# A tuned fused layer (gated cross-attention and a LoRA-routed feed-forward) on one core: new orders of the engines' work, an unrolled program, and the weight preparation behind the first guard scores

### Which function is being tuned?

```python
# x, context: (128, 64, 128) float32; 16 heads of 8; 8 experts of rank 4; hidden 512
q = (_layernorm(x) @ Wq + bq).reshape(B, Tq, H, D)
kv = (context @ Wkv + bkv).reshape(B, Tk, 2, H, D)
attn = softmax(einsum('bqhd,bkhd->bhqk', q, kv[:, :, 0]) * D ** -0.5)
x = x + tanh(g_xattn) * (einsum('bhqk,bkhd->bqhd', attn, kv[:, :, 1]).reshape(B, Tq, C) @ Wo + bo)

h = _layernorm(x)
top1 = argmax(softmax(h @ gate_W.T + gate_b))
base = h @ wi_W.T + wi_b
out = 0
for i in range(8):                       # the expert of each token adds its own LoRA to the shared layer
    inter = relu(base + (h @ lora_A[i].T) @ lora_B[i].T)
    out = out + (top1 == i)[..., None] * (inter @ wo_W.T + wo_b)
x = x + tanh(g_ffn) * out
```

### Which lines change?

Every engine gets a new order of its steps in a body (body d now runs as "now" = d for d from 2 to 14), a list of its own for what were the first four bodies (head) and the last two (tail), and no loop: all bodies are written out, with constant addresses. Loads go out in another order, on other queues, and are counted by four semaphores in place of two. The weights are turned and scaled in steps between those of groups 0 and 1, each with its own semaphore, and each first user waits for its own; the guard scores of group 0 wait for none of them. The bodies of ScalarE (shown), VectorE and GpSimd are re-ordered in the same manner as TensorE's.

```diff
-LAST_LORA = 0
-
-
-def run_bodies(engine, body, prepare=None):
-
-    body(Body(0, -2))
-    if prepare is not None:
-        prepare()
-    for n in range(-2 + 1, 4):
-        body(Body(0, n))
-    with engine.Fori(4 // 4, 4 // 4 + 2) as k:
-        for r in range(4):
-            body(Body(2 * k, r))
-    for n in range(12, 17):
-        body(Body(0, n))
+LAST_LORA = 2
+FIRST_BODY, LAST_BODY = 2, 14
...
+            load_x(group(0))
+            load_c(group(0))
+            load_x(group(1))
+            load_c(group(1))
+            for dst, src in attn_weights:
+                sp.dma_start(dst, src).then_inc(attn_loaded, 16)
+            for dst, src in ffn_weights:
+                sp.dma_start(dst, src, allow_slow_non_contiguous=True).then_inc(ffn_loaded, 16)
...
         @block.scalar
         def _(act):
+            for dst, src in bias_loads:
+                act.dma_start(dst, src).then_inc(bias_loaded, 16)
             for dst, src in front_act:
                 act.dma_start(dst, src).then_inc(front_loaded, 16)
-
-            for dst, src in late_act:
-                act.dma_start(dst, src).then_inc(late_loaded, 16)
 
...
+            def body(d):
+                ahead2 = group(d + 2)
+                ahead = group(d + 1)
+                now = group(d)
+                behind = group(d - 1)
+                copy_cT(ahead2, bank[3])
+                exps(now, 2)
+                q_half(ahead, bank[0])
+                q_by_head(ahead, 2, bank[0])
+                exps(now, 3)
+                q_by_head(ahead, 3, bank[0])
+                q_by_head(ahead, 0, bank[0])
+                q_by_head(ahead, 1, bank[0], True)
+                copy_laT(behind, bank[0])
+                relu(behind, 0, bank[3])
+                relu(behind, 3, bank[2])
+                relu(behind, 1, bank[0])
+                relu(behind, 2, bank[3])
+                ln1_apply(ahead2)
+                ln2_apply(now)
+                copy_mT(ahead, bank[2])
+                k_bias(ahead2, bank[0])
+                copy_x2nT(now, bank[1])
+                exps(ahead, 0)
+                v_spread(ahead2, bank[3])
+                exps(ahead, 1)
+                copy_xnT(ahead2, bank[1])
...
             def guard_scores(i, m, users):
-                if isinstance(i.n, int) and i.n == 0 and m == 0:
-                    pe.wait_ge(w_ready_act, 3)
-                    pe.wait_ge(w_ready_dve, 5)
                 if m == 0:
                     pe.wait_ge(q16_ready, i.n + 1)
...
+            def turn_biases(ps, users):
+                pe.wait_ge(bias_loaded, ALL_BIAS)
+                evacuated(users)
+                pe.transpose(ps[:, 0:3 + NF], biasrows[:, :], ident[0:3 + NF, 0:3 + NF]).then_inc(bias_done, 1)
+
+            def turn_wi(ps, users):
+                pe.wait_ge(ffn_loaded, ALL_FFN)
+                evacuated(users)
+                for f in range(NF):
+                    last = pe.transpose(ps[:, f * P:(f + 1) * P], wirows[:, f, :], ident[:, :])
+                last.then_inc(wiT_done, 1)
+
...
+            def turn_gate(ps, users):
+                pe.wait_ge(ffn_loaded, ALL_FFN)
+                pe.wait_ge(attn_loaded, ALL_ATTN)
+                pe.wait_ge(bvw_ready, 1)
+                evacuated(users)
+                pe.transpose(ps[:, 0:E + ER], gaterows[:, :], ident[0:E + ER, 0:E + ER])
+                pe.matmul(ps[:, P:P + C], bvw[:, :], wonat[:, :], start=True, stop=True).then_inc(gateT_done, 1)
+
+            def turn_lora(ps, users):
+                pe.wait_ge(brows_ready, 1)
+                evacuated(users)
+                for f in range(NF):
+                    last = pe.transpose(ps[:, f * P:(f + 1) * P], brows[:, f].rearrange("p n e -> p (n e)"), ident[:, :])
+                last.then_inc(lora_done, 1)
+
+            pe.wait_ge(idents_made, 3)
+
+            def head():
+                transpose_c(group(0), bank[3], ())
+                turn_biases(bank[3], [(cT_copied, group(0))])
+                project_v(group(0), bank[0], ())
+                project_k(group(0), bank[2], ())
+                transpose_x(group(0), bank[1], ())
+                transpose_c(group(1), bank[2], [(kT_ready, group(0))])
+                project_q(group(0), bank[1], [(xnT_copied, group(0))])
+                guard_scores(group(0), 0, ())
+                guard_scores(group(0), 1, [(max_ready[0], group(0))])
+                project_k(group(1), bank[0], [(vb_ready, group(0))])
+                transpose_x(group(1), bank[3], [(bias_ready, group(0))])
+                project_v(group(1), bank[2], [(cT_copied, group(1))])
+                guard_transpose(group(0), bank[3], [(xnT_copied, group(1))])
+                turn_gate(bank[0], [(kT_ready, group(1))])
+                scores(group(0), 0, [(max_ready[1], group(0))])
+                transpose_c(group(2), bank[1], [(q16_ready, qm_ready, group(0))])
+                project_q(group(1), bank[2], [(vb_ready, group(1))])
+                scores(group(0), 1, [(exps_done[0], group(0))])
+                products(group(0), 0, bank[3], [(mT_copied, group(0))])
+                scores(group(0), 2, [(exps_done[1], group(0))])
+                products(group(0), 1, bank[0], [(gatew_ready, bos_ready, group(0))])
+                scores(group(0), 3, [(exps_done[2], group(0))])
...
             def body(d):
-                ahead2 = d.group(-2)
-                ahead = d.group(-1)
-                now = d.group(0)
-                behind = d.group(1)
+                ahead2 = group(d + 2)
+                ahead = group(d + 1)
+                now = group(d)
+                behind = group(d - 1)
+                transpose_x(ahead, bank[1], [(logits_ready, behind)])
+                transpose_c(ahead2, bank[3], [(vb_ready, ahead)])
                 scores(now, 2, [(exps_done[1], now)])
-                products(now, 0, bank[1], [(x2nT_copied, behind), (kT_ready, ahead), (vb_ready, now)])
-                products(now, 1, bank[2], [(xnT_copied, ahead), (relu_done[0], d.group(2)), (x1_ready, behind)])
+                project_q(ahead, bank[0], [(kT_ready, ahead)])
+                products(now, 1, bank[1], [(xnT_copied, ahead)])
                 scores(now, 3, [(exps_done[2], now)])
-                products(now, 2, bank[0], [(logits_ready, behind), (mT_copied, now)])
-                project_v(ahead, bank[1], [(o_ready[0], now), (kT_ready, ahead)])
-                products(now, 3, bank[2], [(o_ready[1], now)])
+                products(now, 2, bank[3], [(cT_copied, ahead2), (vb_ready, ahead)])
+                project_o(now, 0, bank[1], [(o_ready[1], now)])
+                project_o(now, 1, bank[1])
+                products(now, 3, bank[2], [(o_ready[0], now)])
                 guard_scores(ahead, 0, [(exps_done[3], now)])
-                transpose_c(ahead2, bank[0], [(o_ready[2], now), (cT_copied, ahead)])
-                up_base(behind, 2, bank[1], [(vb_ready, ahead), (o_ready[0], now), (x2nT_copied, behind)])
-                transpose_la(behind, bank[3], [(qm_ready, ahead), (out_ready, d.group(2))])
-                up_base(behind, 3, bank[0], [(cT_copied, ahead2), (o_ready[2], now), (logits_ready, behind)])
-                project_o(now, 0, bank[2], [(o_ready[3], now)])
-                project_o(now, 1, bank[2])
-                project_o(now, 2, bank[2])
-                project_o(now, 3, bank[2])
-                up_lora(behind, 2, bank[1])
-                up_lora(behind, 3, bank[0])
-                up_base(behind, 1, bank[3], [(laT_copied, behind)])
-                up_lora(behind, 1, bank[3])
-                up_base(behind, 0, bank[2], [(x1_ready, now), (relu_done[0], d.group(2))])
-                up_lora(behind, 0, bank[2])
+                project_o(now, 2, bank[1])
+                up_base(behind, 0, bank[3], [(o_ready[2], now)])
+                transpose_la(behind, bank[0], [(q16_ready, qm_ready, ahead)])
+                up_base(behind, 3, bank[2], [(o_ready[3], now)])
+                project_o(now, 3, bank[1])
+                up_lora(behind, 0, bank[3])
+                up_lora(behind, 3, bank[2])
+                up_base(behind, 1, bank[0], [(laT_copied, behind)])
+                up_lora(behind, 1, bank[0])
+                up_base(behind, 2, bank[3], [(relu_done[0], behind)])
+                up_lora(behind, 2, bank[3])
                 guard_scores(ahead, 1, [(max_ready[0], ahead)])
-                project_k(ahead2, bank[1], [(relu_done[2], behind), (vb_ready, ahead)])
-                down(behind, 0, bank[3], [(relu_done[1], behind)])
+                project_k(ahead2, bank[0], [(relu_done[1], behind)])
+                down(behind, 0, bank[3], [(relu_done[2], behind)])
                 down(behind, 1, bank[3])
-                guard_transpose(ahead, bank[0], [(relu_done[3], behind), (cT_copied, ahead2), (o_ready[2], now)])
                 down(behind, 2, bank[3])
```

(268 more changed lines are left out.)

343 lines of the change are left out of this document (251 added, 92 removed).

### What did one profiled run look like?

How to read it: one execution, slowest core, us unless ns; L and a number is a source line. 1 busy time by engine, 2 the same in 40 slices (tenths; PEclk the granted TensorE clock), 3 DMA queues, 4 the chain that set the end, 5 groups by cost and what they waited for, 6 DMA issues and landing times.

```text
span 430.2 us, 18712 instructions
## 1 busy us (share of the span) xinstructions
PE 386.1 (90%) x8016; PEld 277.4 (64%) x8016; DVE 308.5 (72%) x734; ACT 293.5 (68%) x537; POOL 84.5 (20%) x108
## 2 busy tenths in 40 slices
PE   2847689999998999999997999999999999999875
PEld 1515466777676676857675686777677676858554
DVE  5265778696968788786866779696978878685630
ACT  3356587787777877777773777687777777766422
POOL 5022030312213131303113130221313131202110
PEclk9969989999999999999996999999999999999989
DMA  7311001010201010010101101010101000000000
GB/s 175 42 37 40 28 16 38 27 52 12 59 11 54 27 53 27 27 51 28 53 3 53 27 27 50 27 52 3 52 26 53 2 27 4 27 2 28 3 24 26
DMA packets 31773, 14.79 MB, mean 34 GB/s; under 512 B 5791, under 2 KB 31566, under 8 KB 31694
## 3 DMA queue, kind: packets, MB, share of 16 engines
q1 hardware_dynamic: 30734, 12.89, 10.9%
q10 hardware_dynamic: 960, 0.72, 0.5%
HBM read 9.41 MB, written 4.19 MB: 32 GB/s over the span
## 4 chain that ended last, share of the span: by engine, by line
PE 82%; DVE 7%; issue 5%; SPq 2%; ACT 2%; DMA 1%; DVEq 0%; ACTq 0%
PE bank L953 14%; PE bank L938 13%; PE bank L891 7%; PE bank L896 7%; PE s_ps L877 7%; PE bank L822 4%; PE bank L831 4%; PE s_ps L870 3%; PE bank L943 3%; PE bank L921 3%; PE bank L904 3%; PE bank L816 3%; PE s_ps L848 2%; PE bank L913 2%; PE bank L809 2%
## 5 line engine op out<-in xcount | busy, mean ns | idle before, releaser
L512 ACT ACTIVATE pf<-s_ps 128x512 f32<-128x512 f32 x128 | 69.5, 595 | 31.9 <-PE s_ps L877 29.5
L637 DVE TENSOR_REDUCE mx<-s_ps 128x32 bf16<-128x2048 f32 x32 | 73.4, 2293 | 7.7 <-PE s_ps L848 7.7
L387 POOL TENSOR_TENSOR rstd<-var,half_power 128x4 f32<-128x4 f32 x32 | 32.5, 1017 | 231.2 <-DVE var L606 231.2
L644 DVE RECIPROCAL linv<-bank 128x128 f32<-128x128 f32 x64 | 60.9, 952 | 13.6 <-PE bank L896 13.1
L953 PEld LDWEIGHTS bank<-wot,hid 128*128 128x128 f32 x512 | 61.7, 192 | 10.1 <-ACT hid L533 7.2
L938 PE MATMUL bank<-x2nT,wit 128*128 128x512 f32 x128 | 67.7, 611 | 0.0
L953 PE MATMUL bank<-wot,hid 128*128 128x128 f32 x512 | 65.5, 277 | 2.2 <-ACT hid L533 2.2
L896 PE MATMUL bank<-pf,ones 128*32 128x128 f32 x1024 | 46.8, 278 | 7.8 <-issue 7.8
L630 DVE TENSOR_SCALAR km<-kT,masks 128x512 f16<-128x512 f32 x64 | 26.8, 482 | 34.4 <-ACT kT L486 34.4
L533 ACT ACTIVATE hid<-bank,biasc 128x512 f32<-128x512 f32 x64 | 42.2, 685 | 11.6 <-PE bank L943 10.9
L477 ACT ACTIVATE qm<-bank,bqm,masks 128x512 f32<-128x512 f32 x64 | 48.0, 782 | 0.4
(11 more groups left out here) (99 smaller groups left out, 573.9 us busy)
## 6 DMA issues: line engine op xcount, KB each, us to landing
xt<-in_x SPq DMA_DIRECT2D x16, 256.0 KB, 2.7
ct<-in_ctx SPq DMA_DIRECT2D x16, 256.0 KB, 2.8
out<-ot SPq DMA_DIRECT2D x16, 256.0 KB, 2.3
wirows<-in_L_ffn_wi_W ACTq DMA_DIRECT2D x1, 256.0 KB
worows<-in_L_ffn_wo_W ACTq DMA_DIRECT2D x1, 256.0 KB
wkv<-in_L_xattn_Wkv ACTq DMA_DIRECT2D x1, 128.0 KB
wq<-in_L_xattn_Wq ACTq DMA_DIRECT2D x1, 64.0 KB
wonat<-in_L_xattn_Wo SPq DMA_DIRECT2D x1, 64.0 KB
```

Of the source, the lines that this page charges most:

```text
L387: pool.tensor_tensor(to[:, :], var[:, :], half_power[:, :], ALU.pow).then_inc(done, 1)
L512: act.activation(pf[:, p, :, b].rearrange("k g j q -> k g (j q)"), s_ps[:, :, b * J * S:(b + 1) * J * S], ACT.Exp, scale=SCALE).then_inc(( ...
L637: dve.tensor_reduce(mx[:, :, :].rearrange("q j (g r) -> q g r j", g=GH)[:, :, 2 * m:2 * m + 2, :], s_ps[:, :, :].rearrange("q g (r j k) -> ...
L644: dve.reciprocal(linv[:, p, :], ps[:, P:2 * P]).then_inc(linv_ready[p], 1)
```

### What were the times without the change?

| what | value |
|---|---|
| time, median of 3 runs | 430.41 us (430.05 to 432.04) |
| profiled execution, its own time | 432.09 us |
| span of the profiled execution | 430.2 us |
| TensorE (PE) busy | 386.1 us (90%) |
| VectorE (DVE) busy | 308.5 us (72%) |
| ScalarE (ACT) busy | 293.5 us (68%) |
| GpSimd (POOL) busy | 84.5 us (20%) |
| TensorE's weight loads (PEld) | 277.4 us (64%), overlapping its matmuls |

### Faster or slower?

Faster: a run takes 6.5% less time than it did.

The kernel after takes 403.58 us (median of 4 runs, 401.99 to 405.18) against 431.23 us beside it: 27.65 us less, a ratio of 0.9355 (95% interval 0.9303 to 0.9407). The profiled execution has a span of 400.2 us against 430.2 us. TensorE's busy time fell from 386.1 to 378.1 us with the same 8016 matmuls.

The account below looks back on a forecast made before the run. The prediction took TensorE to bound the kernel, with only its idle time removable: 430.4 - 8.5 (steady part) - 12 (head) - 3 (tail) = 406.9 us. It predicted 407 us, between 398 and 417.

Parts of the forecast that it names:

- The steady part: Between 62 and 398 us: about 11.7 us of TensorE idle time, 10.5 of it "issue"; 8.5 us taken off.
- the end: Tail: gating group 15 before most of group 14's down projection covers the transposed adapter's chain; 3 us with ends around it.
- the head: Start: weight preparation goes behind the first guard, about 9.8 us by the guard's start; 12 us in all, an estimate.
- TensorE bounds the kernel and the work stays: Between 62 and 398 us TensorE is busy 324.26 of 336 us; a new order can take away only idle time.
- The term behind the guard: Head after the first guard starts: group 1's work and prepared weights fill further idle time; 2.2 us allowed.
- the 2.7 us ahead of the score matmuls: "Issue" idle time of TensorE between 62 and 398 us, said to come where hundreds of small matmuls follow one another.
- the 7.8 us at the softmax sums: "Issue" idle time of TensorE ahead of the softmax-sum matmuls, said to come where hundreds of small matmuls follow one another.
- The 2.2 us wait for the adapter: Tail: the transposed adapter waits 2.2 us for VectorE; the new order was to cover that chain.
- The rival: Each body: tighter bank reuse makes TensorE wait some 2 us, 13 x 2 = 26 us, about 433 us; slower 0.07.

### Why the forecast held, and where its terms were off

The time fell from 431.23 to 403.58 us. The main cause is the start: the first output of the profiled execution comes 18.55 us earlier, of 30.0 us in all, because the first guard scores no longer stand behind the weight preparation (with it put back ahead of them the kernel took 7.55 us longer), and, by elimination, because the first bodies run in orders of their own. The steady part gives 11.22 us, the end 0.23 us.

The forecast was 406.9 us. Of its three terms the steady part came out 2.7 us too small and the end 2.8 us too large, and that these two misses cancel is luck; the head was 6.55 us too small. The 30.0 us are those of the profiled executions, 432.09 and 401.99 us long; the medians differ by 27.65 us.

- **TensorE bounds the kernel and the work stays: half right.** In the 13 periods between the first and the fourteenth output TensorE is idle for 0.88 us of 299.97 now, so nothing is left to take there by order. That only idle time can be taken away was wrong: its busy time fell by 8.0 us at the same 8016 matmuls, as its mean granted clock rose from 0.972 to 0.996. Of these, 7.1 us lie before the first output, some 2 us of them because 54 fewer matmuls start ahead of it now (1044 in place of 1098).
- **The head, forecast at 12 us, gave 18.55,** some 16.5 us of it for the same work, an estimate. The reason given, that the first guard waits for the weights though its q is ready, was right: the guard starts at 14.64 us in place of 25.46, 10.82 us earlier where 9.8 us had been forecast, and 1.05 us of that is q itself, ready at 14.59 us in place of 15.64. With the weights put back ahead of it and the new orders kept, it started at 22.59 us and the kernel took 411.13 us. The term behind the guard was too small: from the first guard to the first output the stretch shrank from 56.84 to 49.11 us, 7.73 us, where 2.2 us had been allowed. With the weights put back it was 49.74 us, with the loads put back 49.70 us, and with the new cycle but without lists for the first bodies 55.22 us, so by elimination it belongs to the written-out orders of the first bodies; no run changes that list alone. Idle time in the stretch fell from 11.08 to 5.90 us, busy time from 45.76 to 43.21 us, with 43 matmuls fewer in it and the clock at 0.97 in place of 0.89. These are single executions: the kernel before with only its loop written out, its head unchanged, took 60.13 us for the same stretch.
- **The steady part, forecast at 8.5 us, gave 11.22,** and it has two causes that the forecast had merged. Writing out the loop alone shortened the 13 periods from 311.19 to 304.41 us, 6.78 us, of which 4.99 us at one edge, between the loop's two rounds; the median fell by 3.35 us (interval of the ratio 0.9823 to 0.9971). The forecast put the 2.7 us ahead of the score matmuls down to small matmuls in a row, like the 7.8 us at the softmax sums, though it counted on the loop's edge to go. They were that edge, and the 6.05 us at 0.53 of the clock behind it were in no term. The new cycle then took 5.02 us more off (299.39 us): the 7.1 us of "issue" at the softmax sums, still there without the loop, are 1.6 us with it, none of them in these periods.
- **The end, forecast at 3 us, gave 0.23.** The 2.2 us wait for the adapter is gone, as said, but 1.0 us of "issue", 0.4 us for the normalised x and 0.7 us for its transposed copy stand ahead of the last group's gate now, and some 1.5 us of work came into the end from ahead of the fourteenth output. The new cycle without a list for the last bodies ended in 38.33 us, so that list is worth 1.85 us; the 1.62 us by which that end is longer than the 36.71 us of before is about the work that came in.
- **The rival, new waits of 2 us in each body from closer bank reuse, did not come.** It is real close by: with the first products moved back to the small matmuls of their group, TensorE waited 4.9 us in all for the logits' bank and 4.6 us for the transposed x, and the kernel took 425.75 us.

The "issue" stalls come with the old bunch of small matmuls, softmax products and sums close between the scores (7.1 us with the old cycle written out, 8.8 us with the old bunch in the new cycle), and moving two projections out of the run does not bring them (402.55 us). What TensorE lacks in them, the traces point to. In the kernel before, the profile lists a queue of 66 transfers of 16 KB that it calls instruction:

```profile
q8 instruction: 66, 1.08, 1.1%
```

Each of the 13 stalls at the softmax sums ends 1.19 to 1.58 us after one of these transfers has ended, and with the old bunch in the new cycle each of the nine at the scores ends 1.21 to 1.59 us after one. Behind all 66 transfers, stretches of that kind would make up 66 x 0.4 = 26 of the 430 us, so this is hardly chance. The 1.0 us of "issue" in the end of the kernel after is of another kind: the last such transfer had ended 5.3 us before. That TensorE waits for its next instructions in the others is argued from these times alone, as no run changed the transfers; and which length of run is too much, no run here tells.

### What carries over to other kernels?

Read a pipelined kernel in three parts, divided at its first and one of its last outputs, and give each its own term: here the start held 18.55 of 30.0 us. Count the matmuls in each part too, as a new order moves work from one to the other. Put preparation behind the first step that does not need it, and give the first bodies orders of their own, since delay there reached the end almost whole (7.95 us at the guard, 7.55 us in the time). At a loop's edge count the gap and also the time at the lower clock behind it, from the granted clock of the next stretch.

### What did the runs show of the hardware?

- The edge of a loop cost one period 4.99 us (28.49 against 23.50 us written out): TensorE stood 2.66 us, and then worked for 6.05 us at 0.53 of its clock. The Trainium skill, in "Runtime: NRT & Kernel Launch", section "Instruction fetch mechanics", says that a taken branch whose target lies outside the instructions already at hand makes the engine wait for them to be fetched. The trace agrees: the queue called instruction moved 16 KB from 225.31 to 226.34 us and another 16 KB from 226.58 to 228.29 us, and TensorE went on at 229.85 us, 1.56 us after the second.
- The same head, text for text, ran at 0.80 of the clock between 25.46 and 47.00 us in one execution and at 0.59 in another, and its first output came 3.8 us later. In a start with idle gaps like this one, a difference of 4 us between two single executions does not by itself show the effect of an edit.
- Runs of small matmuls stalled TensorE for 0.2 to 1.4 us with no engine and no transfer of data to wait for. The 13 stalls at the softmax sums of the kernel before and the nine at the scores of the bunched one all ended 1.2 to 1.6 us after a 16 KB transfer on the instruction queue. Rows of "issue" are worth comparing with that queue's times.
